# Transposes of normed blocks moved behind scores and products, key loaded in two halves

**Trace summary.** The page is one execution under the profiler, slowest core; times in us unless marked ns, Lnnn a source line. Parts: engine busy times, 40 slices in busy tenths (PEclk is TensorE's granted clock), DMA queues, the critical chain, the costliest instruction groups (busy, mean ns, idle before and its releaser), DMA issues.

```text
span 296.9 us, 6951 instructions
## 1 busy us (share of the span) xinstructions
PE 273.0 (92%) x2144; PEld 217.3 (73%) x2144; DVE 224.2 (76%) x747; ACT 206.3 (69%) x513; POOL 90.3 (30%) x148
## 2 busy tenths in 40 slices
PE   7996999999999999999999999999797689999950
PEld 2796998778778777777768777777555359999940
DVE  2456896897988888888888888888895627888860
ACT  2894539688978978978978978978645236666630
POOL 4014454001112202202202202202203203898884
PEclk9999999999999999999999999999999599999995
DMA  3999210000000000000000000000270021212110
GB/s 105 374 407 403 54 29 0 2 0 2 13 12 10 26 0 11 23 2 9 26 0 9 6 3 9 9 1 11 74 227 12 19 53 31 75 51 66 48 33 7
DMA packets 12877, 16.74 MB, mean 56 GB/s; under 512 B 1693, under 2 KB 10527, under 8 KB 12592
## 3 DMA queue, kind: packets, MB, share of 16 engines
q1 hardware_dynamic: 11456, 13.98, 14.0%
q0 software_dynamic: 1248, 2.14, 2.3%
q10 hardware_dynamic: 144, 0.26, 0.3%
HBM read 11.61 MB, written 5.22 MB: 57 GB/s over the span
## 4 chain that ended last, share of the span: by engine, by line
PE 62%; POOL 13%; DVE 8%; issue 7%; DMA 4%; ACT 3%; POOLq 1%; SPq 0%; DVEq 0%; ACTq 0%
PE b L678 9%; PE b L713 9%; PE b L624 6%; POOL out L513 6%; PE b L632 5%; PE b L625 5%; PE b L626 5%; PE b L634 5%; PE b L633 5%; POOL kp_all L522 5%; PE b L690 4%; PE b L595 1%; PE b L574 1%; DMA keyt_in<-in_keyt 1%; PE b L811 1%
## 5 line engine op out<-in xcount | busy, mean ns | idle before, releaser
L332 ACT ACTIVATE z_all<-b 64x256 f32<-64x256 f32 x184 | 69.4, 377 | 6.7 <-PE b L634 3.4
L474 POOL DMA_INDIRECT routed_rows<-row,posi x16 | 16.8, 1048 | 119.1 <-DVE posi L1189 118.8
L897 ACT ACTIVATE kp_all<-b 128x512 f32<-128x512 f32 x64 | 37.6, 595 | 17.6 <-PE b L626 15.9
L624 PE MATMUL b<-ctxt_hi,a_hi 96*128 96x256 f32 x128 | 39.6, 310 | 0.4 <-DVE split L1089 0.4
L625 PE MATMUL b<-ctxt_lo,a_hi 96*128 96x256 f32 x128 | 36.0, 282 | 0.0
L626 PE MATMUL b<-ctxt_hi,a_lo 96*128 96x256 f32 x128 | 35.9, 281 | 0.0
L978 ACT ACTIVATE kp_all<-b,kp_all 128x128 f32<-128x128 f32 x92 | 26.3, 369 | 13.1 <-PE b L811 13.1
L332 DVE COPY z_all<-b 64x256 f32<-64x256 f32 x72 | 29.8, 413 | 5.2 <-PE b L634 4.3
L678 PE MATMUL b<-kp_all,x1t 128*64 128x512 f32 x128 | 31.0, 605 | 1.8 <-POOL x1t L460 1.5
L713 PE MATMUL b<-z_all,pt_sb 128*64 128x128 f32 x512 | 31.5, 276 | 0.4 <-ACT pt_sb L918 0.3
L713 PEld LDWEIGHTS b<-z_all,pt_sb 128*64 128x64 f32 x512 | 27.7, 137 | 4.7 <-issue 2.2
(11 more groups left out here) (140 smaller groups left out, 570.6 us busy)
## 6 DMA issues: line engine op xcount, KB each, us to landing
ew_all<-in_experts SPq DMA_DIRECT2D x1, 2576.0 KB, 15.8
routed_rows<-pad_row SPq DMA_DIRECT2D x8, 264.0 KB, 3.1
w_all<-in_w SPq DMA_DIRECT2D x1, 2048.0 KB, 20.7
kp_all<-routed_rows SPq DMA_DIRECT2D x23, 66.0 KB, 1.8
x_in<-in_x SPq DMA_DIRECT2D x2, 512.0 KB, 5.7
x1t_all<-in_xt SPq DMA_DIRECT2D x3, 256.0 KB, 4.1
ctxt<-in_ctxt SPq DMA_DIRECT2D x8, 96.0 KB, 2.4
z_all<-in_wqt SPq DMA_DIRECT2D x1, 512.0 KB, 6.9
```

The lines of the kernel that those rows point to most:

```text
L332: return copy(z_all[L * h2:L * (h2 + 1), q, pair, b, 2 * four:2 * four + 2, :], src, *how)
L624: mm(half, ah, ctxt_hi[:, q, :], start=True, stop=False)
L897: m = a(kp_all[:, q, 2 * g[2]:2 * g[2] + 2, :], bank.rearrange("p (c t) -> p c t", t=256), ACT.Copy)
```

**Old kernel.**

| what | before |
|---|---|
| median of three runs (lowest to highest) | 299.95 us (298.77 to 300.22) |
| profiled execution, its time | 298.66 us |
| profiled execution, its span | 296.9 us |
| granted TensorE clock over the span | 0.974 |
| TensorE busy | 273.0 us (92%) |
| VectorE busy | 224.2 us (76%) |
| ScalarE busy | 206.3 us (69%) |
| GpSimd busy | 90.3 us (30%) |

**Reference program.**

```python
# 1: attention over 512 fixed key and value tokens
g = gelu(einsum('bld,sd->bls', x, key))
w = g / norm(g, axis=-1) * sqrt(512)
x = layernorm(x + einsum('bls,sv->blv', w, value))
# 2: cross attention, 16 heads of 64, on a context of 32 x 64 x 96
q, k, v = x @ Wq, ctx @ Wk, ctx @ Wv
x = layernorm(x + softmax(q k^T / 8) v @ Wo + bo)
# 3: eight experts; each token goes to the one with the largest logit
x = layernorm(x + gate * (gelu(x @ W1[e] + b1[e]) @ W2[e] + b2[e]))
```

**Modification.** The key is loaded and split in two halves, and the loads of further token blocks wait for the first half alone. TensorE runs 11 fill matmuls instead of 8 at the start. The transposes of block 0 stand behind the scores of block 3 (were ahead of them), those of block 1 behind the weight products (were ahead of them), those of block 2 ahead of opening group 7 (was 5). ScalarE's copies follow in the same order. VectorE splits the first two context blocks ahead of the fourth block's sums (was behind them), and norms block 1 behind the fourth block's adds of squares (was between them).

```diff
         def _(sp):
-            sp.dma_start(keyt_in[:, :], keyt).then_inc(key_in_ok, 16)
-            sp.wait_ge(key_in_ok, 16)
+            for n in range(2):
+                half = slice(S // 2 * n, S // 2 * (n + 1))
+                sp.dma_start(keyt_in[:, half], keyt[:, half]).then_inc(key_in_ok[n], 16)
+            sp.wait_ge(key_in_ok[0], 16)
             for n in range(1, NB):
...
-            fill(bank[6], 8)
+            fill(bank[6], 11)
...
             def scores(n):
                 pe.wait_ge(x_hi_ok, n + 1)
-                if n == 0:
-                    pe.wait_ge(key_hi_ok, 1)
                 for c in range(SC):
                     i = SC * n + c
+                    if n == 0 and c % 2 == 0:
+                        pe.wait_ge(key_hi_ok, c // 2 + 1)
...
-                    if i == 0:
-                        pe.wait_ge(key_lo_ok, 1)
+                    if n == 0 and c % 2 == 0:
+                        pe.wait_ge(key_lo_ok, c // 2 + 1)
...
             for n in range(NB):
                 scores(n)
+                if n == NB - 1:
+                    x1_transposes(0)
                 if n >= 1:
                     gather(n - 1)
                     square_sums(n - 1)
-                if n >= 2:
-                    x1_transposes(n - 2)
...
             products(1, 1)
+            x1_transposes(1)
...
             for n in range(9):
-                if n == 5:
+                if n == 7:
                     x1_transposes(NB - 2)
                 opening_group(n)
...
                 if n + 2 < NB:
                     split_x(n + 2)
+                if n == NB - 1:
+                    x1t_copy(0)
                 square(n, 2)
                 square(n, 3)
-                if n >= 2:
-                    x1t_copy(n - 2)
...
             for i in range(8):
                 ab_copy(i)
+            x1t_copy(1)
...
-                if n == 5:
+                if n == 7:
                     x1t_copy(NB - 2)
...
-            dve.wait_ge(key_in_ok, 16)
-            v.tensor_copy(key_hi, keyt_in[:, :]).then_inc(key_hi_ok, 1)
-            dve.wait_ge(key_hi_ok, 1)
-            v.tensor_tensor(key_lo, keyt_in[:, :], key_hi.bitcast(F32), ALU.subtract).then_inc(key_lo_ok, 1)
+            def split_key(n):
+                half = slice(S // 2 * n, S // 2 * (n + 1))
+                dve.wait_ge(key_in_ok[n], 16)
+                v.tensor_copy(key_hi[:, half], keyt_in[:, half]).then_inc(key_hi_ok, 1)
+                dve.wait_ge(key_hi_ok, n + 1)
+                v.tensor_tensor(key_lo[:, half], keyt_in[:, half], key_hi[:, half].bitcast(F32), ALU.subtract
+                                ).then_inc(key_lo_ok, 1)
...
-            split_x(0)
-            split_x(1)
-            for n in range(NB):
-                if n >= 2:
-                    stats1(n - 2)
-                add_squares(n, 0)
-                if n >= 2:
-                    norm1(n - 2)
-                if n + 2 < NB:
-                    split_x(n + 2)
-                add_squares(n, 1)
-                add_squares(n, 2)
-                if n >= 1:
-                    mean_squares(n - 1)
...
+            split_key(0)
+            split_x(0)
+            split_key(1)
+            split_x(1)
+            for n in range(NB):
+                if n == NB - 1:
+                    split_ctx(0, 0)
+                    split_ctx(1, 1)
+                if n >= 2:
+                    stats1(n - 2)
+                add_squares(n, 0)
+                if n == NB - 2:
+                    norm1(n - 2)
+                if n + 2 < NB:
+                    split_x(n + 2)
+                add_squares(n, 1)
+                add_squares(n, 2)
+                if n >= 1:
+                    mean_squares(n - 1)
+            norm1(NB - 3)
...
-            split_ctx(0, 0)
-            split_ctx(1, 1)
             for i in range(4):
                 ab_low(i)
```

More of the change, by code:

```diff
@@ L217, in build_program @@
         s_ps = b01[:, :].rearrange("p (h k) -> p h k", k=L)
-        key_in_ok, value_in_ok, ctx_in_ok = sem("key_in_ok"), sem("value_in_ok"), [sem("ctx_in_ok0"), sem("ctx_in_ok1")]
+        key_in_ok, value_in_ok, ctx_in_ok = [sem("key_in_ok0"), sem("key_in_ok1")], sem("value_in_ok"), [sem("ctx_in_ok0"), sem("ctx_in_ok1")]
         x_in_ok = [sem(f"x_in_ok{n}") for n in range(2)]
```

**Effect.** The kernel now needs 1.5% less time.

The changed kernel took 295.54 us (median of four, 295.15 to 296.14) against 300.09 us (298.77 to 300.28) for the kernel before: 4.55 us less, ratio 0.9849 with a 95% interval of 0.9808 to 0.9889. The profiled execution took 295.73 us, its span is 294.0 us; TensorE is busy for 273.9 us (93%), VectorE 224.3 (76%), ScalarE 206.2 (70%), GpSimd 90.2 (31%). The busy times are within 1 us of those before; what went is idle time.

A forecast was written before the change was run, and what follows sets the result against it. TensorE was taken to bound the opening stretch only through what it waits for. From 299.95 us, 0.9 for the start and 2.5 for the order were subtracted: 296.55, say 296.6 us, range 295.2 to 298.6.

The forecast's parts named there:

- The load of the second token block: At the start: two half key loads let the second token block's load go out sooner, 0.9 us earlier.
- TensorE runs on without gaps up to the 20 us mark: Opening stretch: everything up to 20 us follows the earlier second block, so its 0.9 us carries through.
- The order: From 24.55 us to the low parts: moved transposes remove TensorE's 2.29 us wait; some 2.9 us possible, 2.5 counted.
- VectorE must keep up: Before VectorE's last low part at 46.17 us: its 2.81 us of idle time gets filled imperfectly, so 2.5 us.
- Nothing is given back: Behind the opening stretch: the same groups and slots follow, so no gain is lost; no time subtracted.
- The strongest way to slower: VectorE's new order holds the products by say 4 us, more than the 2.29 saved: 301.7 us; slower given 0.03.

**Why the prediction was right in side and range, and 1.1 us short.**

The prediction was 296.6 us, the kernel took 295.54 against 300.09 before. The main cause of the gain is the order of the three engines ahead of the opening key groups: with the transposes and VectorE's work moved but the key still loaded whole, the kernel took 296.02 us beside 300.02 for the kernel before, 4.00 us less; the traces put 2.67 us of this down to idle time that went and 1.19 to a fall of TensorE's clock that no longer came. One table holds the account. Behind the weight products, TensorE runs opening groups of keys and values; the third is the first one that needs VectorE's last low parts. The table gives its start in each profiled execution, and what was left from there to the end of the measured time:

| kernel | time of the profiled execution | third opening group at | rest |
|---|---|---|---|
| before, first trace | 298.66 | 46.23 | 252.43 |
| before, second trace | 299.84 | 47.42 | 252.42 |
| first set of transposes moved alone | 298.62 | 46.24 | 252.38 |
| TensorE's and ScalarE's order alone | 299.20 | 46.77 | 252.43 |
| VectorE's order alone | 303.23 | 50.79 | 252.44 |
| all orders, key whole | 295.92 | 43.56 | 252.36 |
| the change | 295.73 | 42.69 | 253.04 |
| before, fills in the wait | 299.33 | 46.38 | 252.95 |

**The load of the second token block, forecast 0.9 us: right in direction, sized somewhat high, and not all of the start.** The forecast was that half a key lands sooner, so that the next block's load goes out sooner and all behind it follows. The half key landed 0.47 us sooner than the whole one (4.20 against 4.67), and ScalarE split the second block at 7.66 us in place of 8.30, 0.64 sooner; in the seven traces with the key whole it did so at 8.14 to 8.54. With the key put back into one load and eight fill matmuls (their results are not used) in place of eleven, the kernel took 296.02 us, 0.48 more than the change, and the third opening group started 0.87 us later; its second block was split 0.88 us later, and VectorE was behind by 0.87 up to the last low part. So the load accounts for VectorE's side.

TensorE's side has another cause, which the forecast does not name. It gave as reason that TensorE runs on without gaps up to the 20 us mark; but TensorE stood before its first scores, for 0.68 to 1.04 us in the seven traces with the key whole, and in six of them the first score matmuls then took 0.63 us each in place of 0.39, until about 9 to 10 us. With the change's three additional fills it did not stand, and the matmuls took 0.39 us from 7.02 on. In the change TensorE was ready for the third group only 0.20 us ahead of VectorE. Had it still come 1.00 us later, it would have been ready at about 43.5 us, an estimate from these rows, and most of the 0.87 us would have gone. Whether the fills alone kept the matmuls fast was not tried, and the two parts of the start were not separated.

**The order, forecast 2.5 us: right in mechanism, and 2.67 against the trace it was read from** (46.23 less 43.56, key whole). As the second block was split 0.24 us later in that run (8.54 against 8.30), the order itself saved 2.91 us behind it. The 2.29 us that TensorE stood for the normed block 0 were not worth 2.29 us by themselves. When the first set of transposes alone was moved, TensorE waited 2.19 us at the next set instead and the third opening group stayed at 46.24. With all transposes moved and VectorE as before, TensorE waited 1.75 us for VectorE's square sums, and the median was 298.22 us. With VectorE's order alone it was 303.07, since the norm of block 1 then comes behind square sums that TensorE delivers late. Together they gave 296.02. The forecast had this condition as "VectorE must keep up", and counted it by VectorE's three idle times, 2.81 us together, cut to 2.5 for an imperfect fit; all three are gone after the change, so nothing had to be taken off.

**The term that was missing: what TensorE's wait does to its own clock.** The forecast subtracted terms read in one execution of 298.66 us from a median of 299.95. Most executions of the kernel before took near 300.0 us. In one of these, of 299.84 us, the granted clock was 0.82, 0.50 and 0.83 in the three stretches of 2 us behind the wait, where it was 1.00 in the execution of 298.66; the third opening group came 1.19 us later and the time was 1.18 us longer. Filling the wait of the kernel before with eight useless matmuls kept the clock at 1.00 and brought the median from 299.87 to 298.99. So the wait cost most executions about a microsecond more than the trace showed, and taking it away gave that back too. That is about the 1.1 us by which the forecast was short. In the traces, start 0.87, order 2.67 and clock 1.19 make up the 4.73 us between 47.42 and 42.69; as differences of four traces in a row they must add up, and the runs with the key put back and with the fills in the wait are what show them one by one.

The Trainium skill, page "TensorE: Matmul & The Clock Gate", section "What's actually happening", states that the engine's clock is at half rate by default and that activity lifts it. The traces agree as to the levels: the granted clock was 0.50 (1.2 GHz) or 1.00 (2.4 GHz), with values between only in stretches in which it changed, and it fell after TensorE had stood.

**"Nothing is given back": not quite in the profiled execution.** The forecast said that nothing changes behind that point. The rest is 253.04 us where six others have 252.4. The fill matmuls ahead of the experts took 7.18 us in place of 6.46, and the matmuls behind them no longer waited for the first routed rows (the tokens sorted for the experts), as they did for 0.64 us in the first trace of before. The same happened in the kernel before with fills in its wait (rest 252.95, fills 7.19), so it is not peculiar to the change; in both the clock rose later among those fills.

**The strongest way to slower**, that VectorE's new order holds the products, did not come; but without the moved transposes that order did cost 3.05 us, so the danger was real.

**What to carry to other kernels.**

A wait of the busiest engine is worth what its removal leaves, not its length: follow the chain to the next thing that engine needs, and move the work of the engine that feeds it in the same step. Here TensorE's and ScalarE's half of the move was worth 1.80 us, VectorE's half alone cost 3.05, and the whole was worth 4.00. Look also at how the timed executions lie against the profiled one: where the trace is of one that is faster than the median, something in the others costs time, and the granted clock behind TensorE's waits is a place to look.

**What the runs showed of the hardware.**

The clock's fall was not a matter of the wait's length alone. In the kernel before it fell behind a wait of 1.60 us in one execution and not behind one of 2.29 us in another; it fell behind 1.75 us with TensorE's order alone and behind 1.72 and 1.28 us with VectorE's order alone, and not behind 2.19 us with the first set moved. What decides it was not isolated. Each fall seen took the granted clock to 0.50 over a whole stretch of 2 us; behind the wait of 1.75 us 16 gathering matmuls took 3.51 us for 2.03.

At the start of the kernel the column of the granted clock did not tell the rate. It shows 1.00 there in all eight traces, yet eight fill matmuls took 3.59 us at the start (0.45 us each) and the seven recorded ones took 1.67 us in the wait of the kernel before (0.24 each). The rows' own durations have to be read beside it.
